# Three stages with a meeting of all engines between them, or one program per engine with part of the next stage's preparation moved ahead

**Trace summary.** How to read it: one execution, slowest core, us unless ns; L and a number is a source line. 1 busy time by engine, 2 the same in 40 slices (tenths; PEclk the granted TensorE clock), 3 DMA queues, 4 the chain that set the end, 5 groups by cost and what they waited for, 6 DMA issues and landing times. The chain is left out here.

```text
span 960.1 us, 18113 instructions
## 1 busy us (share of the span) xinstructions
PE 880.7 (92%) x5163; PEld 766.5 (80%) x5164; DVE 702.7 (73%) x1364; ACT 319.7 (33%) x866; POOL 488.8 (51%) x347
## 2 busy tenths in 40 slices
PE   4699899489999999999999999999878999899777
PEld 2378677489999999999999999999856787677566
DVE  6933983588778878778888777888738846883892
ACT  4325662421222221222221222221235634561582
POOL 2504770093670841919329192810007765776675
PEclk9899999799999999999999999999979999999988
DMA  9212556364361551645416354411041126114211
GB/s 341 99 44 100 209 198 246 87 201 117 104 175 43 146 150 44 173 113 155 133 44 188 109 168 111 139 44 44 22 136 51 45 77 187 35 30 135 84 45 66
DMA packets 118575, 111.34 MB, mean 116 GB/s; under 512 B 86608, under 2 KB 91728, under 8 KB 118544
## 3 DMA queue, kind: packets, MB, share of 16 engines
q1 hardware_dynamic: 22128, 64.52, 20.0%
q10 hardware_dynamic: 89136, 22.56, 10.6%
q0 software_dynamic: 7280, 23.86, 7.4%
HBM read 81.03 MB, written 29.88 MB: 116 GB/s over the span
## 5 line engine op out<-in xcount | busy, mean ns | idle before, releaser
L1325 DVE STREAM_TRANSPOSE banks<-act 32x224 f32<-32x224 f32 x624 | 263.9, 423 | 11.4
L86 PE MATMUL bank<-whi,xTh 128*128 x624 | 215.7, 346 | 14.4 <-DVE xTl L1315 12.3
L88 PE MATMUL bank<-whi,xTl 128*128 x624 | 216.0, 346 | 0.0
L87 PE MATMUL bank<-wlo,xTh 128*128 x624 | 214.6, 344 | 0.0
L1082 POOL CAST whi<-shared 128x1536 fp32r<-128x1536 f32 (+2 forms) x49 | 67.5, 1377 | 207.9 <-PE bank L1193 160.2
L1089 POOL TENSOR_TENSOR wlo<-shared,whi 128x1536 fp32r<-128x1536 f32 (+1 forms) x42 | 151.2, 3600 | 3.4
L86 PEld LDWEIGHTS bank<-whi,xTh 128*128 128x128 f32 x624 | 118.2, 189 | 17.2 <-issue 15.6
L87 PEld LDWEIGHTS bank<-wlo,xTh 128*128 128x128 f32 x624 | 118.2, 189 | 2.3
L88 PEld LDWEIGHTS bank<-whi,xTl 128*128 128x128 f32 x624 | 117.9, 189 | 0.3
L86 PE MATMUL bank<-whi,aTh 128*128 x234 | 92.5, 395 | 7.4 <-DVE aTh L1334 7.4
L1239 ACT ACTIVATE aTh<-banks 128x896 fp32r<-128x896 f32 x39 | 35.9, 919 | 177.8 <-DVE banks L1325 177.8
(11 more groups left out here) (277 smaller groups left out, 1627.1 us busy)
## 6 DMA issues: line engine op xcount, KB each, us to landing
shared<-in_experts SPq DMA_DIRECT2D x28, 768.0 KB, 4.4
shared<-in_experts SPq DMA_DIRECT2D x14, 832.0 KB, 4.5
xrow<-dispatched_rows ACTq DMA_DIRECT2D x156, 64.0 KB, 2.7
expert_rows<-ysb ACTq DMA_DIRECT2D x39, 256.0 KB, 2.1
xb<-in_x SPq DMA_DIRECT2D x4, 1024.0 KB, 8.3
first_raw<-in_experts SPq DMA_DIRECT2D x4, 768.0 KB, 8.5
res<-in_x SPq DMA_DIRECT2D x12, 256.0 KB, 4.8
out<-res SPq DMA_DIRECT2D x12, 256.0 KB, 2.3
```

The lines of the kernel that those rows point to most:

```text
L86: nc.tensor.matmul(out, hi, rhi, start=first, stop=False)
L87: nc.tensor.matmul(out, hi, rlo, start=False, stop=False)
L88: return nc.tensor.matmul(out, lo, rhi, start=False, stop=last)
L1325: last = v.transpose(aT[32 * j:32 * (j + 1), :, 32 * i:32 * (i + 1)], act[32 * i:32 * (i + 1), :].rearrange("p (c f) -> p c f", c=AC) [:, ...
```

**Old kernel.**

| what | value |
|---|---|
| median of three runs | 960.77 us (958.92 to 961.47) |
| the profiled execution's own time | 961.68 us |
| span of the profile | 960.1 us |
| mean granted clock of TensorE | 0.974 |
| busy: TensorE, weight loads | 880.7 us (92%), 766.5 us (80%) |
| busy: VectorE, GpSimd, ScalarE | 702.7 us (73%), 488.8 us (51%), 319.7 us (33%) |
| memory traffic | 111.34 MB, 116 GB/s on average |

**Task.**

```python
def reference(x, conv_w, conv_b, wq, bq, wk, bk, wv, bv, wo, bo, proj_w, proj_b, gate_w, w1, w2, w3):
    # x: (4, 512, 512)
    xn = layernorm(x)
    # attention: blocks of 128 rows, 16 heads of 64
    q, k, v = split(conv1d(xn, conv_w, 3 taps, SAME) + conv_b, 3)        # 128 wide each
    qh, kh, vh = q @ wq + bq, k @ wk + bk, v @ wv + bv
    p = softmax(where(causal, qh / 8 @ kh.T, -1e9))
    attn = ((p @ vh) @ wo + bo) @ proj_w + proj_b
    # experts: each row goes to its two best of 8, 800 hidden units
    top_vals, top_idx = top_k(softmax(xn @ gate_w.T), 2)
    w_full = zeros.at[row, top_idx].add(top_vals / sum(top_vals))
    act = silu(xn @ w1.T) * (xn @ w3.T)
    ffn = einsum(w_full, act @ w2.T)
    return x + attn + ffn
```

**Change tried.** The three stages become five functions each, one per engine, and one `Block` runs them one after the other, so no engine waits for all others at a stage's end. Waits on semaphores stand where a buffer passes from one stage to the next (`y_copied`, `lo_split`, `hB_done`, `y_done`, `front_out`, `base_stored`). Buffers are placed by an `Arena` at fixed addresses; the first rows and their transposed halves move to the end of the memory, so that they lie over nothing of the first stage. SyncE loads the first rows ahead of the first expert's weights, and the second rows too. Two of the seven weight pieces of the first expert and the first rows are split within the last steps and the output of the first attention. `base` gets four buffers in place of two. Pure changes of indentation are left out below.

```diff
 def build(...):
-        t["base_stored"] = [ctx.enter_context(nc.semaphore(f"base_stored{i}")) for i in range(2)]
+        t["base_stored"] = [ctx.enter_context(nc.semaphore(f"base_stored{i}")) for i in range(TPB)]
-        t["first_loaded"] = ctx.enter_context(nc.semaphore("first_loaded"))
+        t["first_loaded"] = [ctx.enter_context(nc.semaphore(f"first_loaded{i}")) for i in range(FIRST)]
...
-        front(nc, t, banks, x, gate, weights, experts, xn_d, xg_d, base_d)
-        experts_block(nc, t, banks, experts, (conv_w, wq, wk, wv), xg_d, y_d)
-        back(nc, t, banks, x, weights, xn_d, y_d, base_d, out)
+        middle = experts_block(nc, ctx, t, banks, experts, (conv_w, wq, wk, wv), xg_d, y_d)
+        stages = (front(nc, ctx, t, banks, x, gate, weights, experts, xn_d, xg_d, base_d), middle,
+                  back(nc, ctx, t, banks, x, weights, xn_d, y_d, base_d, out))
+        block = ctx.enter_context(nc.Block())
+
+        @block.sync
+        def _(sp):
+            for sync, _, _, _, _ in stages:
+                sync(sp)
...
 class Attention:
     def pe_proj(self, pe, b, between, fill=None):
             if r == 2 * HP:
                 if self.first:
                     pe.wait_ge(self.conv_hi, PROJ)
                     pe.wait_ge(self.conv_lo, PROJ)
+                else:
+                    pe.wait_ge(self.last_copied, EXPERT_TILES)
...
 def front(...), sync:
         sp.wait_ge(sent, 16 * TOPK * NT)
+        t["load_rows"](sp, 0)
         for i in range(FIRST):
             at = slice(PIECE_AT[i], PIECE_AT[i + 1])
-            sp.dma_start(t["first_raw"][:, at], experts[0, :, at]).then_inc(t["first_loaded"], 16)
+            sp.dma_start(t["first_raw"][:, at], experts[0, :, at]).then_inc(t["first_loaded"][i], 16)
         for n in range(TPB):
             sp.wait_ge(A.out_ready, n + 1)
-            sp.dma_start(base_d[n * P:(n + 1) * P, :], base[:, n % 2, :]).then_inc(base_stored[n % 2], 16)
+            sp.dma_start(base_d[n * P:(n + 1) * P, :], base[:, n, :]).then_inc(base_stored[n], 16)
 front, scalar:
-        A.act_steps(a, 0, lambda g: A.act_fill(a, 1, g, (t["qkvh"], t["qkvl"])))
+        def fill(g):
+            A.act_fill(a, 1, g, (t["qkvh"], t["qkvl"]))
+            if g >= STEPS - 2:
+                a.wait_ge(A.s_done, STEPS)
+                t["hi_first"](a, g - (STEPS - 2))
+            if g == STEPS - 1:
+                t["hi_xT"](a, 1)
+
+        A.act_steps(a, 0, fill)
 front, vector:
         d.wait_ge(A.pjb_loaded, 16)
+        t["turn_x"](d, 1)
+        t["lo_first"](d, 0)
         for n in range(TPB):
+            if n == 2:
+                t["lo_first"](d, 1)
+            if n == 3:
+                t["lo_xT"](d, 1)
             d.wait_ge(A.out_done, n + 1)
-            if n >= 2:
-                d.wait_ge(base_stored[n % 2], n // 2 * 16)
-            v.tensor_tensor(base[:, n % 2, :], banks[OUT_BANKS[n]][:], A.pjb[:], ALU.add).then_inc(A.out_ready, 1)
+            v.tensor_tensor(base[:, n, :], banks[OUT_BANKS[n]][:], A.pjb[:], ALU.add).then_inc(A.out_ready, 1)
...
 def experts_block(...):
+    def hi_first(a, i):
+        if i < FIRST:
+            a.wait_ge(t["first_loaded"][i], 16)
+        else:
+            a.wait_ge(raw_loaded[FIRST % 2], 16)
+        if i == FIRST - 1:
+            a.wait_ge(t["front_out_done"], TPB)
+        if i == FIRST:
+            a.wait_ge(t["front_out"], TPB)
+        hi_part(nc.scalar, i, None if i < FIRST else FIRST % 2, WCOLS).then_inc(hi_split, 1)
+
+    def lo_first(d, i):
+        d.wait_ge(hi_split, i + 1)
+        lo_part(nc.vector, i, None if i < FIRST else FIRST % 2, WCOLS).then_inc(lo_split, 1)
 experts_block, sync:
         for n in range(FIRST, 2 * NPC):
+            if n == FIRST + 1:
+                load_rows(sp, 1)
             load(n // NPC, n % NPC, n % 2, n - 1 if n >= FIRST + 2 else None)
 experts_block, gpsimd:
         pool.wait_ge(lo_split, NPC)
+        for stored in t["base_stored"]:
+            pool.wait_ge(stored, 16)
 experts_block, tensor:
+        pe.wait_ge(t["front_out"], 2)
         tile(0, before=False)
+        pe.wait_ge(t["front_out"], TPB)
         tile(1)
 experts_block, scalar:
-        load_rows(0)
-        a.wait_ge(t["first_loaded"], 16 * FIRST)
-        for i in range(FIRST):
-            if i == 2:
-                hi_xT(1)
-                load_rows(1)
-            hi_part(s, i, None, WCOLS).then_inc(hi_split, 1)
-        a.wait_ge(raw_loaded[FIRST % 2], 16)
-        hi_part(s, FIRST, FIRST % 2, WCOLS).then_inc(hi_split, 1)
+        for i in range(2, NPC):
+            hi_first(a, i)
         tile(0, before=False)
 experts_block, vector:
-        for i in range(NPC):
-            if i == 1:
-                turn_x(1)
-            if i == 2:
-                lo_xT(1)
-                for stored in t["base_stored"]:
-                    d.wait_ge(stored, TPB // 2 * 16)
-            d.wait_ge(hi_split, i + 1)
-            lo_part(v, i, None if i < FIRST else i % 2, WCOLS).then_inc(lo_split, 1)
+        for i in range(2, NPC):
+            lo_first(d, i)
         tile(0, before=False)
...
 def back(...), sync:
+        sp.wait_ge(t["y_done"], EXPERT_TILES)
         A.load_small(sp)
 back, gpsimd:
+        pool.wait_ge(t["hB_done"], EXPERT_TILES)
         A.constants(pool)
 back, tensor:
         pe.wait_ge(A.zeroed, 4)
+        pe.wait_ge(t["lo_split"], NE * NPC + WSPLITS)
```

More of the change, by code:

```diff
@@ L48 @@
 DUMP = SLOTS
+SBUF_END = 229344
 FA, FB = 3 * P, FF - 3 * P
@@ L93, in aligned, with __init__, here, __call__ @@
     return -(-at // 32) * 32
+class Arena:
+    def __init__(self, nc, at):
+        self.nc, self.at = nc, at
+    def here(self):
+        self.at = aligned(self.at)
+        return self.at
+    def __call__(self, name, shape, dt=F32):
+        at, size = self.here(), 4
+        for n in shape[1:]:
+            size *= n
+        self.at = at + size
+        assert self.at <= SBUF_END, name
+        return self.nc.alloc_sbuf_tensor_at(name, shape, dt, offset=at)
 def Chain(eng, semaphore):
@@ L154, in build, with _, __init__ @@
         weights = (conv_w, columns, wq, wk, wv, bv, wo, proj_w, proj_b)
-        front(nc, t, banks, x, gate, weights, experts, xn_d, xg_d, base_d)
-        experts_block(nc, t, banks, experts, (conv_w, wq, wk, wv), xg_d, y_d)
-        back(nc, t, banks, x, weights, xn_d, y_d, base_d, out)
+        middle = experts_block(nc, ctx, t, banks, experts, (conv_w, wq, wk, wv), xg_d, y_d)
[6 more added lines that the diff above has]
+                sync(sp)
+        @block.gpsimd
+        def _(pool):
+            for _, gpsimd, _, _, _ in stages:
+                gpsimd(pool)
+        @block.tensor
+        def _(pe):
+            for _, _, tensor, _, _ in stages:
+                tensor(pe)
+        @block.scalar
+        def _(a):
+            for _, _, _, scalar, _ in stages:
+                scalar(a)
+        @block.vector
+        def _(d):
+            for _, _, _, _, vector in stages:
+                vector(d)
 class Attention:
-    def __init__(self, nc, ctx, t, banks, weights, name, first):
+    def __init__(self, nc, ctx, arena, t, banks, weights, name, first):
         def sb(what, shape, dt=F32):
-            return ctx.enter_context(nc.sbuf_tensor(name + what, shape, dt))
+            return arena(name + what, shape, dt)
         def sem(what):
@@ L176, in __init__ @@
         self.nc, self.banks, self.ident, self.weights = nc, banks, t["ident"], weights
-        qk_at = aligned(nc.sbuf_base)
+        qk_at = arena.here()
         self.qk = sb("qk", [P, 2, HP, LEN])
         self.wo_s, self.pj_s = sb("wo_s", [P, HP, W]), sb("pj_s", [P, DM])
-        self.pjb_at = aligned(nc.sbuf_base)
+        self.pjb_at = arena.here()
         self.pjb = sb("pjb", [P, DM])
-        cw_at = aligned(nc.sbuf_base)
+        self.cw_at = cw_at = arena.here()
         cw = sb("cw", [P, 2, TAPS * DC, NO], F32R)
@@ L187, in __init__ @@
             self.vh, self.oT = sb("vh", [P, TPB, H * DH]), sb("oT", [P, HP, LEN])
-        pw_at = aligned(nc.sbuf_base)
+        pw_at = arena.here()
         pw = sb("pw", [P, PROJ, 2, H * DH], F32R)
@@ L205, in __init__ @@
         self.pwh, self.pwl = pw[:, :, 0, :], pw[:, :, 1, :]
-        self.pT_at = aligned(nc.sbuf_base)
+        self.pT_at = arena.here()
         self.pT = sb("pT", [P, GH, P])
@@ L214, in __init__ @@
         self.columns, self.bvb, self.first = t["columns"], t["bvb"], first
+        self.last_copied = t["y_copied"]
         self.cb, self.bqs, self.bks, self.bos = (
@@ L1363, in back @@
-def back(nc, t, banks, x, weights, xn_d, y_d, base_d, out):
-    ctx = ExitStack()
-    with ctx:
-        def sb(name, shape, dt=F32):
-            return ctx.enter_context(nc.sbuf_tensor(name, shape, dt))
-        def sem(name):
-            return ctx.enter_context(nc.semaphore(name))
-        slot, gates = t["slot"], t["gates"]
-        A = Attention(nc, ctx, t, banks, weights, "b_", first=False)
-        RING = (6, 7)
-        NB = BATCH - 1
```

(254 more changed lines are left out.)

1145 lines of the change are left out of this document (568 added, 577 removed).

**Outcome.** The kernel now needs 1.1% less time.

The changed kernel takes 949.84 us in the median of four runs (947.15 to 955.10) against 961.12 us (958.92 to 961.95): a ratio of 0.989 with an interval of 0.985 to 0.994. A second series of the same kernel gave 0.990 (0.988 to 0.993), 951.00 against 959.21 us. The forecast of 948.5 us would be a ratio of 0.987 in the first series and 0.989 in the second, inside both intervals, but not every step of it held.

A forecast was written before the change was run, and what follows sets the result against it. The prediction took TensorE's idle wait for the other engines at both stage meetings as what acts there; 10 us at the first plus 2 us at the second gave 12 us, so about 948.5 us, range 943 to 954.

The forecast's parts named there:

- VectorE's new chain of about 7.3 us: First meeting: from 164.61, transpose, two splits, three base adds and the rows' low part, 6.8 us, with gaps 7.3; TensorE starts at 171.9.
- Part is given back before the second tile: Five more splits, about 9 us, and the last base add precede the second tile's row transpose; tile at 184 to 185, before 195.16.
- about 10 us remain: First meeting: what stays of the gap's 12.25 us and the clock after the part given back before the second tile.
- Some 2 us of the slow clock: First expert tile: runs partly slow, granted clock 0.7 from 168 to 192 us; 2 us taken for that.
- The second meeting's removal gains 2 us: Experts to third stage: 2.46 us idle and a slow first matmul; projection follows at once, next rows' loads only about 1 us sooner.
- Late weights hold ScalarE inside the last attention steps: First weights, queued behind a row load, land after 165 and delay output, base adds, splits; about 965 us; slower overall 0.04.
- The sum of 12 us: Whole kernel: 10 us at the first meeting plus 2 us at the second, giving about 948.5 us.

**Why the prediction was right, and where it was not.**

The main cause: TensorE's wait between the first attention and the experts shrank. From the start of the last output matmuls to the first expert matmul the old kernel takes 13.38 us, the changed one 3.54 and, in a repetition, 3.52. Experiments split these 9.8 us into three parts. With only the row loads issued ahead (meetings and preparation as before) it was 9.25 us: 4.1 us for the loads (and the four base buffers and moved row buffers, which came with them; the old kernel with the row buffers alone moved took 12.46 us, so 3.2 to 4.1). From there, removing the meetings alone gave 6.87, moving the splits and the transpose alone 6.70, both 3.52: 2.4 to 3.4 us for each, depending on which comes last. The forecast's chain took the rows as landed; that they were comes from the load moved ahead, which it did not count by itself.

- **VectorE's new chain of about 7.3 us lets the experts begin at about 171.9.** Right: 171.27, and by that chain; the transpose took 0.73, each split 1.73 us, and TensorE waited last for the rows' lower half from VectorE.
- **Part is given back before the second tile, forecast at 184 to 185; about 10 us remain.** Nearly right: 182.38 in the profiled run, 184.83 in the repetition. The five remaining splits took 7.7 us (7.01 and 0.68) instead of the 9 forecast. The gain from the last output matmul to the second tile was 12.5 us in the first (27.18 to 14.65) and 11.1 in the second (16.10).
- **Some 2 us of the slow clock come back.** About half of it did. In the old kernel 5.9 us of the first tile's work ran at the lower clock level (1.2 GHz, a granted clock of 0.50 from 181.36 to 187.22 us). In the changed kernel the first tile ran at full clock, but the second began slow (0.63 from 182.38 to 187 us), and in the repetition it was the first tile again (0.72 from 171 to 176 us); the slow spell lasted 3.4 us in both. At half pace 2.5 us less of it are worth some 1.2 us, an estimate. The slow spell moved and became shorter; it did not go.
- **A term left out of the sum: the moved row buffers.** Every tile in the loop takes 13.15 us instead of 13.08, which over 37 tiles is 2.4 us. The old kernel with nothing but these buffers moved shows the same 13.15 us. So of the 11 to 12.5 us at the start of the experts 8.5 to 9.5 are left at their end.
- **The second meeting's removal gains 2 us.** Wrong in sign. From the start of the last expert product to the first value projection the old kernel takes 24.97 us, the changed one 26.89 and 27.00, with about 9 us of TensorE's work in it at the lower clock level in all three. The meeting's idle of 2.46 us did go, but TensorE then waited 5.27 us for the next rows, where the old kernel showed no wait at that transpose. ScalarE issued their load 0.7 us earlier behind its last result copy, about as the step assumed, but 1.25 us behind SyncE's first loads instead of 0.57, and TensorE was ready for them much earlier. With SyncE's loads held back until the rows had landed the wait was 1.14 us and the stretch 22.61 us. With this meeting alone put back the stretch was 23.77 us and the time unchanged (951.41 against 951.00 us). In all five kernels with this meeting the stretch took 22.44 to 24.97 us, in the three executions without it and with SyncE's loads not held back 26.89 to 27.07; how much of this spread is the clock is not settled, the sign is.
- **Late weights hold ScalarE inside the last attention steps and make the kernel slower: a rival of little weight.** It did not come about: ScalarE waited 0.66 us for the first piece at 155.39, with 5.14 us of idle still left ahead of the output step.
- **The sum of 12 us.** It met the profiled pair (12.6 us), partly by luck: that execution's third stage, from the first value projection to the last add, took 225.16 us, at a granted clock of 0.98 in its last attention against 0.93 in the old kernel's, while the repetition of the same kernel took 231.14 and the old kernel 231.91. Some 2.0 us of it were lost again at its end, behind the last add. What the traces show as lasting is 11.1 to 12.5 us at the start of the experts, less 2.6 to 3.0 in their loop and 1.9 to 2.0 at the second meeting, so 6.5 to 7.6 us; the repeated series measured 8.2 us by its medians. The range held both.

Behind the attention there is a second limit that the forecast did not look at, GpSimd. Its sums take 234 to 236 us from the landing of the third stage's small weights, and in the changed kernel ended 2.9 us before VectorE's last add began. Behind them comes GpSimd's drain at the end of the block, which takes 7.51 us in the changed kernel; in the old one it takes 3.66 us there and another 3.90 us at the first meeting, where TensorE was still at work on the attention. So in the profiled execution of the changed kernel GpSimd was the last to end, at 947.25 us, 2.0 us behind SyncE (945.28); in the repetition it ended at 950.03 us, ahead of SyncE's 953.38. With the small loads delayed by some 4 us the stretch at the second meeting gained 4.4 us and the kernel still lost 4.3: VectorE's last add waited 7.42 us for GpSimd, and GpSimd's drain ended 4.6 us behind SyncE. So a gain at the second meeting needs both chains moved.

What is open: why the granted clock in the last attention differs between executions of one kernel, what of the addresses slows the tile, and why GpSimd's drain in one block takes as long as the old kernel's three together.

**What to carry to other kernels.**

A meeting between stages costs what can only be issued behind it: ask for each of the next stage's inputs when its load could start, its preparation could run, and which engine stands idle meanwhile; load, preparation and meeting gave about a third of the gain each here. When an engine is freed to run ahead, look up what it will ask for first and which other loads stand in the queues at that time. Before shortening one chain, read how far behind the next one ends, up to the last instruction of its engine: work that a meeting held off the critical path can come back at the kernel's end.

**What the runs showed of the hardware.**

The place of an operand in the memory changed TensorE's pace: with the row buffers at the end of the memory, and the second stage's other buffers moved up with it, a tile of 67 matmuls took 13.15 us instead of 13.08, in all eight traces with this placement and not in the one without. The 0.07 us gather over the first half of the tile, two or three nanoseconds a matmul. The third stage of one kernel took 225 and 231 us in two executions, with granted clocks of 0.98 and 0.95 in its last attention. GpSimd's drains at the ends of the blocks took 3.90, 0.04 and 3.66 us in the kernel of three blocks, 3.91 and 3.65 in one of two, and 7.51 us at the end of the kernel of one block.
